# First-layer router fed with rows before their norm, through centred and channel-weighted router weights

## The diff under test

The output projection's sum goes to `xc`. From there TensorE transposes the rows as they are, ScalarE (no longer VectorE) copies them out, and the logits are taken with `gw`. `gw` is made once, in two new jobs at steps 17 and 18: the channel weights are transposed, VectorE multiplies them on the gate weights, and a product with the centring matrix takes the mean off. The centring matrix `cen` is built early ("numbers", step 6) and no longer in the recurrence stage. A new VectorE operation ("scale0") multiplies the logits, after the choice, by each row's factor; the softmax's exponential waits for it. The layernorm and "xn2" are computed as before, from `xc`. Places in the plan: for the first three batches xT moves from +30 to +27, xn2 from +28 to +30; for the last batch xT comes at +23 and the logits at +24, ahead of post2 and xn2. Left out of the diff are only the declarations of buffers and the semaphore.

```diff
--- before.py
+++ after.py
@@ -106,6 +106,8 @@
     at(3, ("job", "t2", 0, 1), ("q", 0, 1), ("xbo", 0))
     at(16, ("job", "wo", 0))
     at(6, ("numbers", 0))
+    at(17, ("job", "rmsT", 0))
+    at(18, ("job", "mean", 0))
     for b in range(1, B):
         base = per * (b - 1)
         first = 3 if b == 1 else 0
@@ -129,11 +131,16 @@
         at(base + 20, ("job", "ctxT", 2 * b + 1))
         at(base + 21, ("job", "cxT", b))
         at(base + 22, ("job", "out", b), ("post", b))
-        at(base + 23, ("post2", b))
-        at(base + 24, ("rms", b))
-        at(base + 28, ("xn2", b))
-        at(base + 30, ("job", "xT", b))
-        at(base + 31, ("job", "logits", b))
+        if b < B - 1:
+            at(base + 23, ("post2", b))
+            at(base + 24, ("rms", b))
+            at(base + 27, ("job", "xT", b))
+            at(base + 30, ("xn2", b))
+            at(base + 31, ("job", "logits", b), ("scale0", b))
+        else:
+            at(base + 23, ("job", "xT", b), ("rms", b))
+            at(base + 24, ("job", "logits", b), ("post2", b), ("scale0", b))
+            at(base + 25, ("xn2", b))
         at(base + 32, ("job", "rank", b))
         at(base + 33, ("scatter", b))
     plan += [("score", 0), ("exp", 0, 0), ("exp", 0, 1), ("qr", 0), ("ids", 0), ("score", 1)]
...
@@ -445,7 +455,7 @@
                  "corr": JOB, "t1r": bank[3], "t2r": CTX}
         n_early = len(early)
         job_bank = [early[j[0]] if k < n_early else JOB for k, j in enumerate(jobs)]
-        by_act = ("wqT", "fold", "zT", "cxT", "wo")
+        by_act = ("wqT", "fold", "zT", "cxT", "wo", "xT")
         done, n_of = [], {"a": 0, "d": 0}
         for j in jobs:
             e = "a" if j[0] in by_act else "d"
@@ -604,6 +614,7 @@
                     eng.wait_ge(s_var, variance[e])
                     if b:
                         eng.wait_ge(s_pow, power[("rms", b - 1)])
+                        eng.wait_ge(s_scaled0, b)
                     eng.tensor_scalar(dev[:, 0, :], mv[:, 1, :, 1], 1.0, 1e-5, ALU.mult, ALU.add).then_inc(s_gstep, 1)
                     eng.tensor_scalar(dev[:, 1, :], mv[:, 1, :, 1], 1.0 + 1e-6, 1e-11, ALU.mult, ALU.add)\
                        .then_inc(s_gstep, 1)
@@ -620,7 +631,7 @@
                 elif kind == "post2" and b < B - 1:
                     eng.wait_ge(s_pow, power[("post", b)])
                     for t in range(TB):
-                        eng.tensor_scalar(xb[:, b * TB + t, :], xb[:, b * TB + t, :], mv[:, 1, t, 0:1],
+                        eng.tensor_scalar(xb[:, b * TB + t, :], xc[:, b * TB + t, :], mv[:, 1, t, 0:1],
                                           rstd[:, 1, t:t + 1], ALU.subtract, ALU.mult).then_inc(s_x1, 1)
             nvar = len(variance)
 
@@ -729,13 +740,17 @@
                         eng.wait_ge(s_ca[0], 16)
                         eng.activation(xnT[:, 0:S], job_bank[k], ACT.Identity, bias=A("beta"), scale=A("gamma"))\
                            .then_inc(s_outa, 1)
+                    elif name == "xT":
+                        if b:
+                            eng.wait_ge(s_job, number[("logits", b - 1)] + 1)
+                        eng.activation(xnT2[:, :], job_bank[k], ACT.Copy).then_inc(s_outa, 1)
                     else:
                         if b:
                             eng.wait_ge(s_job, number[("out", b - 1)] + 1)
                         eng.activation(cxT, job_bank[k], ACT.Copy).then_inc(s_outa, 1)
 
             def router_exp():
-                eng.wait_ge(s_pick[0], B)
+                eng.wait_ge(s_scaled0, B)
                 eng.activation(lg[:, 0:NTOK * E0], lg[:, 0:NTOK * E0], ACT.Exp).then_inc(s_rte, 1)
 
             def experts(l, nt, F, func):
@@ -1010,15 +1025,22 @@
                             mm = eng.matmul(bk[:, t * D:(t + 1) * D], cxT[:, t * P:(t + 1) * P], wo[:, :],
                                             start=True, stop=True)
                     elif name == "xT":
-                        eng.wait_ge(s_xn2, TB * (a[0] + 1))
+                        eng.wait_ge(*after("out", a[0]))
                         for t in range(TB):
                             mm = eng.transpose(bk[:, t * P:(t + 1) * P], xc[:, a[0] * TB + t, :], ident)
                     elif name == "logits":
                         eng.wait_ge(*after("xT", a[0]))
+                        eng.wait_ge(*after("mean", 0))
+                        for t in range(TB):
+                            mm = eng.matmul(bk[:, t * E0:(t + 1) * E0], xnT2[:, t * P:(t + 1) * P], gw[:, :],
+                                            start=True, stop=True)
+                    elif name == "rmsT":
                         eng.wait_ge(s_cb, 16)
-                        for t in range(TB):
-                            mm = eng.matmul(bk[:, t * E0:(t + 1) * E0], xnT2[:, t * P:(t + 1) * P], C("gate"),
-                                            start=True, stop=True)
+                        mm = eng.transpose(bk[:, 0:P], C("rms"), ident)
+                    elif name == "mean":
+                        eng.wait_ge(*after("rmsT", 0))
+                        eng.wait_ge(s_cen, 1)
+                        mm = eng.matmul(bk[:, 0:E0], cen[:, :], gated[:, :], start=True, stop=True)
                     elif name == "rank":
                         mm = ranks(0, a[0], bk)
                     mm.then_inc(s_job, 1)
@@ -1293,6 +1315,8 @@
                     own()
                     eng.memset(run[:, :].rearrange("p (e i) -> p e i", i=each)[:, :, 0:1], 0.0).then_inc(count(s_v), 1)
                     eng.wait_ge(s_cb, 16)
+                    eng.scalar_tensor_tensor(out=cen[:, :], in0=C("ones"), scalar=-1.0 / D, in1=A("ident"),
+                                             op0=ALU.mult, op1=ALU.add).then_inc(count(s_cen), 1)
                     for rows in (xcw, xbw):
                         eng.tensor_scalar(rows[:, :, D].bitcast(I32), C("thr0", 0, NTOK), rowsum[:, 0:1], -1.0,
                                           ALU.add, ALU.add).then_inc(count(s_v), 1)
@@ -1347,13 +1371,20 @@
                     eng.wait_ge(s_cb, 16)
                     eng.wait_ge(s_x1, TB * (b + 1))
                     eng.wait_ge(s_pow, power[("rms", b)])
+                    eng.wait_ge(s_job, number[("xT", b)] + 1)
                     for t in range(TB):
                         eng.scalar_tensor_tensor(out=xc[:, b * TB + t, :], in0=xb[:, b * TB + t, :],
                                                  scalar=rstd[:, 3, t:t + 1], in1=C("rms"),
                                                  op0=ALU.mult, op1=ALU.mult).then_inc(count(s_xn2), 1)
                 elif kind == "post":
                     b = w[0]
-                    stats(lambda t: xb[:, b * TB + t, :], 1, s_var)
+                    stats(lambda t: xc[:, b * TB + t, :], 1, s_var)
+                elif kind == "scale0":
+                    b = w[0]
+                    eng.wait_ge(s_pow, power[("post", b)])
+                    own()
+                    part = by_tile(lg[:, b * TB * E0:(b + 1) * TB * E0], E0)
+                    eng.tensor_tensor(part, part, over_e(rstd[:, 2, :], E0), ALU.mult).then_inc(count(s_scaled0), 1)
                 elif kind == "job" and jobs[w[0]][0] not in by_act:
                     k = w[0]
                     name, *a = jobs[k]
@@ -1414,12 +1445,12 @@
                     elif name == "out":
                         b = a[0]
                         eng.wait_ge(s_xbo, b + 1)
-                        eng.tensor_tensor(xb[:, b * TB:(b + 1) * TB, :], bk.rearrange("p (t d) -> p t d", t=TB),
+                        eng.tensor_tensor(xc[:, b * TB:(b + 1) * TB, :], bk.rearrange("p (t d) -> p t d", t=TB),
                                           xb[:, b * TB:(b + 1) * TB, :], ALU.add).then_inc(count(s_outd), 1)
-                    elif name == "xT":
-                        if a[0]:
-                            eng.wait_ge(s_job, number[("logits", a[0] - 1)] + 1)
-                        eng.tensor_copy(xnT2[:, :], bk).then_inc(count(s_outd), 1)
+                    elif name == "rmsT":
+                        eng.tensor_tensor(gated[:, :], C("gate"), bk[:, 0:E0], ALU.mult).then_inc(count(s_outd), 1)
+                    elif name == "mean":
+                        eng.tensor_copy(gw[:, :], bk[:, 0:E0]).then_inc(count(s_outd), 1)
                     elif name == "logits":
                         b = a[0]
                         eng.wait_ge(s_cb, 16)
@@ -1523,8 +1554,6 @@
             gates(0, E0)
             experts(0, NT0, F0, WW0, wp0)
             eng.wait_ge(s_cr, 16)
-            eng.scalar_tensor_tensor(out=cen[:, :], in0=C("ones"), scalar=-1.0 / D, in1=A("ident"), op0=ALU.mult, op1=ALU.add)\
-               .then_inc(count(s_cen), 1)
             for c in range(NC):
                 eng.tensor_tensor(cwb[:, c:c + 1], R("cw", 3 * c + 2, 1), R("bin", c, 1), ALU.mult).then_inc(count(s_cwb), 1)
             for kind, b, *half_of in middle:
```

(3 more changed lines are left out.)

## The program it belongs to

```python
x = _layernorm(x + L0_attention(x))          # no weight, no bias; eps 1e-5
# first layer's expert stage
ms = jnp.mean(x * x, axis=-1, keepdims=True)
xn = x * jax.lax.rsqrt(ms + EPS) * rms_w      # rms_w: one weight per channel
logits = jnp.einsum('btd,ed->bte', xn, gate_w)  # 8 experts
scores = jax.nn.softmax(logits, axis=-1)
top1_idx = jnp.argmax(scores, axis=-1)
top1_score = jnp.max(scores, axis=-1)
# the chosen expert: silu(xn @ W1[e] + b1[e]) @ W2[e] + b2[e], times top1_score
x = _layernorm(x + that)
# then layer 1: gated convolution and recurrence, layernorm, 14 experts of which one is chosen, layernorm
```

## Baseline

| what | value |
|---|---|
| median of three runs | 557.54 us |
| profiled execution, its own time | 559.45 us |
| its span | 557.6 us |
| TensorE matmuls busy | 453.4 us (81%) |
| VectorE busy | 356.3 us (64%) |
| ScalarE busy | 267.7 us (48%) |
| GpSimd busy | 248.8 us (45%) |

### Profiler output for the unedited kernel

The page is one execution under the profiler, slowest core; times in us unless marked ns, Lnnn a source line. Parts: engine busy times, 40 slices in busy tenths (PEclk is TensorE's granted clock), DMA queues, the critical chain, the costliest instruction groups (busy, mean ns, idle before and its releaser), DMA issues. The chain is left out here.

```text
span 557.6 us, 9872 instructions
## 1 busy us (share of the span) xinstructions
PE 453.4 (81%) x3109; PEld 318.8 (57%) x3109; DVE 356.3 (64%) x893; ACT 267.7 (48%) x547; POOL 248.8 (45%) x260
## 2 busy tenths in 40 slices
PE   9798999999999999999656999269799797177760
PEld 7564565665756666666433999234376366166650
DVE  4976667677867687667344566366756675636772
ACT  2356567656576566767300555246444230044442
POOL 3452563466572763240213355233651654525561
PEclk9999999999999999999977999769989798579895
DMA  8599999999997000000211320360000000122205
GB/s 300 117 170 173 172 216 326 186 185 196 191 181 128 0 2 15 7 1 1 92 52 37 78 67 26 119 289 0 0 2 1 1 19 20 38 62 70 73 17 152
DMA packets 69395, 52.72 MB, mean 95 GB/s; under 512 B 3238, under 2 KB 67245, under 8 KB 68704
## 3 DMA queue, kind: packets, MB, share of 16 engines
q1 hardware_dynamic: 66656, 47.84, 42.8%
q0 software_dynamic: 2688, 4.25, 2.6%
HBM read 21.30 MB, written 32.09 MB: 96 GB/s over the span
## 5 line engine op out<-in xcount | busy, mean ns | idle before, releaser
L708 ACT ACTIVATE arena<-banks 128x512 f32<-128x512 f32 x128 | 76.4, 597 | 86.9 <-PE banks L921 86.7
L921 PE MATMUL banks<-ca,work 128*128 128x128 f32 x512 | 82.2, 283 | 18.8 <-ACT arena L708 14.1
L701 ACT ACTIVATE work<-banks,nmax 128x512 f32<-128x512 f32 x128 | 80.7, 686 | 13.8 <-DVE nmax L1321 13.6
L921 PEld LDWEIGHTS banks<-ca,work 128*128 128x128 f32 x512 | 53.6, 140 | 56.2 <-issue 43.5
L1321 DVE TENSOR_REDUCE nmax<-banks 128x2 f32<-128x1024 f32 x64 | 78.4, 1224 | 2.2
L903 PE MATMUL banks<-arena 32*128 32x512 f32 (+3 forms) x256 | 60.1, 435 | 0.0
L892 PEld LDWEIGHTS banks<-arena 32*128 32x128 f32 x256 | 41.3, 184 | 30.5 <-issue 23.2
L892 PE MATMUL banks<-arena 32*128 32x128 f32 x256 | 55.2, 295 | 0.7 <-DVE corr L1401 0.7
L1046 PE MATMUL banks<-t,arena 128*128 128x128 f32 x300 | 47.7, 298 | 6.5 <-DVE arena L1438 2.8
L1309 DVE COPY_PREDICATED banks<-ca,banks 128x256 f32<-128x256 uint32 x64 | 27.3, 426 | 38.8 <-PE banks L892 38.6
L1046 PEld LDWEIGHTS banks<-t,arena 128*128 128x128 f32 x300 | 41.2, 207 | 11.0 <-issue 9.3
(11 more groups left out here) (221 smaller groups left out, 828.9 us busy)
## 6 DMA issues: line engine op xcount, KB each, us to landing
regions<-zeros SPq DMA_DIRECT2D x15, 1040.0 KB
regions<-zeros SPq DMA_DIRECT2D x9, 1032.0 KB, 20.6
arena<-wp_in SPq DMA_DIRECT2D x1, 4624.0 KB, 25.8
arena<-wp_in SPq DMA_DIRECT2D x1, 4494.0 KB, 14.8
arena<-ct_in SPq DMA_DIRECT2D x2, 1024.0 KB, 9.4
arena<-regions SPq DMA_DIRECT2D x29, 65.0 KB
arena<-cb_in SPq DMA_DIRECT2D x1, 1660.0 KB, 8.5
arena<-regions SPq DMA_DIRECT2D x23, 64.5 KB
```

The costliest lines, as they stand in the source:

```text
L701: eng.activation(prob[:, r, :], bank[r], ACT.Exp, bias=nmax[:, s % 2, jj:jj + 1]).then_inc(s_exp, 1)
L708: eng.activation(probT[:, v % 2, j0 + jj, :, i % 2 * P:(i % 2 + 1) * P], PT.rearrange("p (t q) -> p t q", t=TB), ACT.Copy).then_inc(s_pTs, 1)
L921: mm = eng.transpose(PT[:, t * P:(t + 1) * P], prob[:, 2 * (s % 2) + jj, t * P:(t + 1) * P], ident)
```

## Expected

TensorE was taken to bound attention, and a serial chain without overlap the tail. Tail -3.2, attention +2.8 and centring matrix -0.2 made about -0.6 us, hence 557.0 us, range 554.0 to 559.6.

## On the chip

New time over old: 1.0043, so close to no change.

Over 35 runs of each the kernel before took 559.67 us in the median and the changed kernel 562.37 us: ratio 1.0043, 95% interval 1.0026 to 1.0060, so about 2.4 us slower by the ratio and 2.7 us by the medians. The profiled executions happen to lie closer: span 557.9 us after and 557.6 us before; that of the changed kernel took 559.65 us, which is 2.7 us under its median. Single executions of either kernel scatter by some microseconds, so the traces are read by stage, and whole times by medians.

The account below looks back on a forecast made before the run.

Parts of the forecast that it names:

- The collisions: Attention, steps 27 and 43: transposes wait behind a query job in the shared bank, about 0.9 us twice.
- The step that failed: Attention's sum, +2.8 to +3 us: bank waits at steps 27 and 43, two weight jobs, ScalarE's copies.
- The scaling of the logits: Tail, behind the choice: a VectorE operation of 0.2 us, counted there with the two sweeps.
- The two weight jobs: Attention, before z transposes and k projection of steps 17 and 18: small matmul, VectorE operation, handovers, about 0.5 us.
- ScalarE's copy: Attention: copies of the transposed rows squeezed between exponentials, perhaps 0.1 us each.
- The premise under these terms: Attention steps: TensorE is the limit, 99% busy by the slices, so a stall of TensorE is time lost.
- The tail: After the last batch's output projection: nothing overlaps; positions end near 290.3 instead of 293.74, 3.4 us earlier.
- slow logits: Tail: logits at granted clock 0.50 take 1.85 us, not 0.96 at full clock; the gain is then 2.6 us.
- VectorE's sweeps behind the choice: Tail: two sweeps of 1.14 us each, with choice and scaling, outlast the ranks; then 0.65 to the positions.
- the fillers in front of the transposes: Tail: TensorE first finishes filler matmuls of 3.63 us, so transposes start at 282.95, 3.66 us earlier.
- The -0.2 us for the centring matrix: Later stage, behind attention: the centring matrix is no longer built there, saving 0.2 us.
- The forecast's way to the slower side: First expert tile: fillers end earlier, opening tiles run longer at half clock, attention stalls paid in full: 559 us.

## Afterwards

### Why the prediction was wrong

**The outcome and its main cause.** Forecast were 557.0 us (554.0 to 559.6), a change of about -0.6 us; measured were 562.37 beside 559.67 us, ratio 1.0043, about +2.4 us. The main cause is what the change does to the first three batches and the two jobs that make the new router weights (the weight jobs), all inside attention: it made attention 4.72 us longer (242.36 to 247.08 us from VectorE's second to its last maximum over the scores), and the serial tail behind it, from the sum of the last projection to the positions, gave back only 3.03 us (14.12 to 11.09). With the first three batches left as they were and the weight jobs put in steps that hold no other job, attention was 0.08 us longer than before and the kernel took 556.48 us beside 558.67 (ratio 0.9945, 0.9913 to 0.9977). With only the last batch's router put back as it was, it took 565.83 us beside 561.32. Tail gains, attention loses, and the loss is the larger.

**The level.** The forecast stood on a median of three runs, 557.54 us; 35 runs of the kernel before gave 559.67. That alone put the range 2 us too low. The forecast change of -0.6 us added to 559.67 would still have missed by 3 us, and 562.37 lies above the range moved up by those 2 us. The chance of 0.66 stood on a change within 0.5%, where the ratio does lie; but the sign of the change was wrong, and the interval reaches to 0.6%.

**The collisions were foreseen, and their waits well priced.** All jobs share a bank of PSUM, and VectorE must empty a query job out of it before TensorE may start the transposes of the same step; the prediction gave this about 0.9 us at steps 27 and 43 each. The trace has two waits of 0.9 us there, and 0.4 and 0.3 us in front of the jobs behind the two weight jobs.

**The step that failed: the waits were taken for nearly the whole cost of attention.** The sum had +2.8 to +3 us for attention (its own terms, 0.9 twice, 0.5 twice and 0.1 three times, make 3.1), and 4.72 were measured. The waits above make 2.5 us. The terms that were mis-sized:
- The transposes, 0.6 us of TensorE each, were taken as moved work that costs nothing. They lengthened the steps that they came to by all of it and gave back only a part where they left. In the first batch step 27 lost 1.55 us, 0.9 by the wait and the rest by the transposes themselves; step 30, which they left, gave back 0.43. In the second batch the net loss was 1.44 us. With the transposes and the weight jobs both moved to steps without another job, the delay up to step 30 was 0.11 us.
- The scaling of the logits, 0.2 us of VectorE, stood in the sum for the tail alone. In the first batch it cost attention 0.34 us at step 31, where VectorE was the engine that the next step waited for. The prediction had no term for it there.
- The two weight jobs were set at about 0.5 us each and cost 1.40 together. In steps 14 and 15, which hold no other job, they cost 0.11.
- The third batch's transposes, with no collision, were set at 0.1 for ScalarE's copy and cost 0.4. It was not the copy: with VectorE's copy the step lost 0.43. That TensorE's own 0.6 us had again come to a step which it bounds fits, and is argued only from this.

The premise under these terms was that TensorE limits attention, "99% busy". The digits of a slice say 90% or more; TensorE's matmuls were busy 215.06 of the 230 us from 30 to 260 us in the kernel before, 93.5%.

**The tail was nearly right.** Forecast were 3.4 us, or 2.6 with slow logits, and the sum took 3.2 without saying why; measured were 3.03. The logits ran at the granted clock of 1.00 as expected (1.03 us instead of 1.85), and VectorE's sweeps behind the choice outlasted the ranks. What was off was the fillers in front of the transposes: 4.70 instead of 3.63 us, at a granted clock of 0.50 and 0.67 where it had been 0.77. In the profiled runs of the other kernels with the new order, which had other clocks there, the tail was 9.76 to 11.00 us. These fillers now hold up the path: VectorE stood idle for 4.67 us until the logits. The -0.2 us for the centring matrix, which left the stage of the second layer, is not seen: up to that layer's first statistics the stage took 0.3 us longer.

**The forecast's way to the slower side was there, but small.** It was that fillers ending earlier would leave the first expert tiles at half clock for longer, for 559 us. The granted clock over their first 3 us was 0.66 before and 0.50 after; from the first expert tile to the next layer's first statistics it was 56.2 us before and 56.5 after. Most of the slower side came by a term of the sum itself.

**What stays open.** With all of the change in free steps, attention still lost 1.7 us: 0.3 at step 31 with the scaling, and most of the rest between steps 34 and 38, where the moved sweep of the first batch ran beside GpSimd. Its profiled run wrote the positions 2.2 us earlier than the kernel before, yet the kernel came to 1.0002 (0.9972 to 1.0032); with one trace of each kernel this is not explained. Nor is it known how much of a gain in the tail a changed clock just before it takes back as a rule: in the one trace with the last batch alone changed it was 1.8 of 3.9 us. Whether some placement of the first three batches is free of cost was not found; that they have nothing to gain is argued from their place inside attention.

### What to carry to other kernels

A reordering that pays in the last, serial round of a pipeline should first be tried in that round alone: here the same edit in the overlapped rounds saved nothing that the time shows, and collided. When work moves between steps, price it at both ends: here a moved job of 0.6 us was paid in full where it came, and gave back 0.43 us where it had left. Price every operation that the edit adds in every round, also one of 0.2 us. And when jobs share a bank, two in one step cost the producer a wait for the consumer's operation, here 0.9 us, so look for a step without one before anything else.

### What was not expected of the hardware

- The same VectorE sweep of four 128x128 tiles ("xn2") with two operands in SBUF took 1.13 us with GpSimd idle, 2.17 beside the end of GpSimd's layernorm tiles and one more GpSimd operation of 1.04 us, and 2.92 beside two GpSimd operations of 1.30 and 1.08 us. The Trainium skill, page "SBUF — State Buffer", section "SBUF: two separate sides", says that a VectorE operation with two SBUF inputs and a GpSimd operation that reads SBUF exclude each other at a shared pair of ports, for whole instructions. The longer sweeps agree with it; the records do not show who held the ports.
- A stall can cost twice. With the transposes and the weight jobs moved, TensorE waited 1.00 us behind a late sweep, its granted clock was 0.72 over the next 2.1 us and 0.53 over the 2.4 us behind them, a matmul pair of 1.02 us took 1.85, and attention's delay grew from 0.45 to 3.35 us over three steps. With the transposes alone moved the same wait came, the granted clock stayed at 1.00, and the delay grew by 1.66 us. The two levels are the 1.2 and 2.4 GHz that the Trainium skill gives in "TensorE: Matmul & The Clock Gate", section "What's actually happening"; here they read 0.50 and 1.00 in the granted clock.
- Run-to-run scatter was 556.45 to 563.14 us for the kernel before on 35 runs. The median of its first three runs lay 2 us under that of the 35.
